# Expert layers with unpadded lists: 32 tiles, 39 masked steps, register addresses

## What was changed

The eight lists now follow one another without padding, so 4,096 rows fill exactly 32 tiles. A tile that holds rows of several experts is worked on once for each of them: 39 steps (`NS`), each a tile and an expert, both read at run time. A step multiplies the whole tile by its expert's weights; the result is added to the tile's rows under a mask that is one where the row belongs to that expert. Turned tiles and results lie in rings of 16, addressed by a register; VectorE zeroes a tile's results when it copies the turned tile. `wcur` holds the first weights and the biases alone, 644 columns; `g2` reads the second weights where they were loaded, at a register address. Gathers and scatters are 32 each; the scatter of tile t waits for step t + 7.

```diff
-NT = 2 * T + E - 1
-NTP = 40
+NT = 2 * T
+NS = NT + E - 1
+NSP = 40
+RING = 16
 WROW = 2 * CH + HK + P
+WCUR = CH + HK + P
...
-        wcur = flat_units(19 * CH, 3 * WROW).rearrange("p (q r) -> p q r", q=3)
+        wcur = flat_units(19 * CH, 3 * WCUR).rearrange("p (q r) -> p q r", q=3)
         hf = flat_units(26 * CH, 2 * CH).rearrange("p (q n) -> p q n", q=2)
-        xg, xgT, yo = (flat_units((28 + z) * CH, CH).rearrange("p (q d) -> p q d", d=P) for z in range(3))
+        xg = flat_units(28 * CH, CH).rearrange("p (q d) -> p q d", d=P)
+        y_plus = flat_units(29 * CH, 2 * P).rearrange("p (q d) -> p q d", d=P)
+        xgT = flat_units(31 * CH, RING * P).rearrange("p (q d) -> p q d", d=P)
+        yo = flat_units(35 * CH, RING * P).rearrange("p (q d) -> p q d", d=P)
...
-            nc.vector.wait_ge(s_route, 8)
+            nc.vector.wait_ge(s_route, 7)
             link(nc.vector.tensor_tensor_scan(inc8.rearrange(flat8), later[:].rearrange(flat8), total, 0.0, ALU.mult,
                                               ALU.add))
-            link(nc.vector.tensor_scalar(n_of.bitcast(I32), inc8[:, :, T - 1], float(P - 1), None, ALU.add))
-            link(nc.vector.tensor_scalar(n_tiles.bitcast(I32), n_of.bitcast(I32), 7, None, ALU.logical_shift_right))
-            link(nc.vector.tensor_copy(n_tiles_f, n_tiles.bitcast(I32)))
-            link(nc.vector.tensor_tensor_scan(tiles_to, ones[:].to_broadcast([P, E]), n_tiles_f, 0.0, ALU.mult, ALU.add))
-            link(nc.vector.tensor_tensor(tiles_from, tiles_to, n_tiles_f, ALU.subtract))
+            n_of = inc8[:, :, T - 1]
+            link(nc.vector.tensor_tensor_scan(ends, ones[:].to_broadcast([P, E]), n_of, 0.0, ALU.mult, ALU.add))
+            link(nc.vector.tensor_tensor(base, ends, n_of, ALU.subtract))
...
-            link(nc.vector.tensor_tensor(cmp8, tiles_to.unsqueeze(1).to_broadcast([P, NTP, E]),
-                                         count[:, 0:NTP].unsqueeze(2).to_broadcast([P, NTP, E]), ALU.is_le))
-            link(nc.vector.tensor_reduce(slot_f, cmp8[:, 0:32], AX_X, ALU.add))
-            link(nc.vector.tensor_reduce(slot_i[:, 0:NTP - 32], cmp8[:, 32:NTP], AX_X, ALU.add))
-            nc.vector.tensor_scalar(expert_of[:, 0:32].bitcast(I32), slot_f, float(E - 1), None, ALU.min)
-            nc.vector.tensor_scalar(expert_of[:, 32:NTP].bitcast(I32), slot_i[:, 0:NTP - 32], float(E - 1), None,
-                                    ALU.min).then_inc(S["expert_ready"], 1)
+            nc.vector.tensor_scalar(steps.bitcast(I32), ends, float(P - 1), None, ALU.add)
+            link(nc.vector.tensor_copy(whole.bitcast(I32), base))
+            nc.vector.tensor_scalar(steps.bitcast(I32), steps.bitcast(I32), 7, None, ALU.logical_shift_right)
+            link(nc.vector.tensor_scalar(whole.bitcast(I32), whole.bitcast(I32), 7, None, ALU.logical_shift_right))
+            link(nc.vector.tensor_tensor(steps, steps.bitcast(I32), whole.bitcast(I32), ALU.subtract))
+            link(nc.vector.tensor_tensor_scan(steps_to, ones[:].to_broadcast([P, E]), steps, 0.0, ALU.mult, ALU.add))
+            link(nc.vector.tensor_tensor(steps, steps_to, steps, ALU.subtract))
+
+            by_step = count[:, 0:NSP].unsqueeze(2).to_broadcast([P, NSP, E])
+
+            def by_expert(v):
+                return v.unsqueeze(1).to_broadcast([P, NSP, E])
+
+            nc.vector.tensor_tensor(begun, by_expert(steps), by_step, ALU.is_le)
+            link(nc.vector.tensor_tensor(ended, by_expert(steps_to), by_step, ALU.is_le))
+            nc.vector.tensor_tensor(is_at, begun, ended, ALU.subtract)
+            link(nc.vector.tensor_reduce(expert_f, ended, AX_X, ALU.add))
+            nc.vector.tensor_scalar(expert_of.bitcast(I32), expert_f, float(E - 1), None, ALU.min
+                                    ).then_inc(S["expert_ready"], 1)
 
             nc.vector.wait_ge(*S("hot_done", 1))
-            token_p, token_n = bank[7][:, 0:NTP], bank[7][:, NTP:2 * NTP]
-            link(nc.vector.tensor_copy(cmp8.rearrange("p j e -> p (j e)")[:, 0:2 * NTP], bank[7][:, 0:2 * NTP]))
-            token_p, token_n = (cmp8.rearrange("p j e -> p (j e)")[:, z * NTP:(z + 1) * NTP] for z in range(2))
-            pad = cmp8.rearrange("p j e -> p (j e)")[:, 2 * NTP:3 * NTP]
-            nc.vector.scalar_tensor_tensor(out=pad, in0=token_n, scalar=0.0, in1=spare[:], op0=ALU.is_equal, op1=ALU.mult)
-            link(nc.vector.scalar_tensor_tensor(out=token_n, in0=token_p, scalar=2.0 * T, in1=token_n, op0=ALU.mult,
-                                                op1=ALU.add))
-            link(nc.vector.scalar_tensor_tensor(out=rows_i.bitcast(I32), in0=token_n, scalar=-1.0, in1=pad, op0=ALU.add,
-                                                op1=ALU.add))
-            nc.vector.tensor_scalar(rows_in.bitcast(I32), rows_i.bitcast(I32), 2 * T * P - 1, None, ALU.bitwise_and
+            link(nc.vector.tensor_copy(token_np, bank[7][:, 0:2 * NT]))
+            link(nc.vector.scalar_tensor_tensor(out=token_np[:, 0:NT], in0=token_np[:, 0:NT], scalar=2.0 * T,
+                                                in1=token_np[:, NT:2 * NT], op0=ALU.mult, op1=ALU.add))
+            nc.vector.tensor_scalar(rows_i.bitcast(I32), token_np[:, 0:NT], -1.0, None, ALU.add
                                     ).then_inc(S["rows_ready"], 1)
+
+            link(nc.vector.tensor_tensor(steps, whole.bitcast(I32), steps, ALU.subtract))
+            for v, to in ((steps, tile_f), (base, from_f), (ends, to_f)):
+                link(nc.vector.tensor_tensor(of_at, is_at, by_expert(v), ALU.mult))
+                link(nc.vector.tensor_reduce(to, of_at, AX_X, ALU.add))
+            link(nc.vector.tensor_tensor(tile_f, tile_f, count[:, 0:NSP], ALU.add))
+            link(nc.vector.tensor_scalar(tile_f, tile_f, float(NT - 1), None, ALU.min))
+            nc.vector.tensor_copy(ring_of.bitcast(I32), tile_f)
+            link(nc.vector.tensor_scalar(pos_f, tile_f, float(P), row_of[:], ALU.mult, ALU.add))
+            nc.vector.tensor_scalar(ring_of.bitcast(I32), ring_of.bitcast(I32), RING - 1, None, ALU.bitwise_and)
+            nc.vector.tensor_tensor(mask, from_f, pos_f, ALU.is_le)
+            link(nc.vector.tensor_tensor(to_f, to_f, pos_f, ALU.is_gt))
+            nc.vector.tensor_tensor(mask, mask, to_f, ALU.mult).then_inc(S["expert_ready"], 1)
...
-                nc.vector.tensor_copy(wcur[:, j % 3, :], experts[:, bass.ds(e, 1), :].squeeze(1)).then_inc(S["w_ready"], 1)
-
-            def tile_in(j):
-                nc.vector.wait_ge(*S("x_turned", j + 1))
-                if j >= 2:
-                    nc.vector.wait_ge(*S("h_done", j - 1))
-                nc.vector.tensor_copy(xgT[:, j % 2, :], bank[4 + j % 2][:, 0:P]).then_inc(S["xt_tile"], 1)
-
-            def tile_out(j):
+                nc.vector.tensor_copy(wcur[:, j % 3, :], experts[:, bass.ds(e, 1), 0:WCUR].squeeze(1)).then_inc(S["w_ready"], 1)
+
+            def tile_in(t):
+                nc.vector.wait_ge(*S("x_turned", t + 1))
+                if t >= RING:
+                    nc.vector.wait_ge(*S("h_done", t - RING + E))
+                    nc.vector.wait_ge(*S(f"put{t % 4}", 16 * ((t - RING) // 4 + 1)))
+                nc.vector.memset(yo[:, t % RING, :], 0.0)
+                nc.vector.tensor_copy(xgT[:, t % RING, :], bank[4 + t % 2][:, 0:P]).then_inc(S["xt_tile"], 1)
+
+            def step_out(j):
+                r = nc.vector.value_load(ring_of[0:1, j:j + 1].bitcast(I32), min_val=0, max_val=RING - 1)
                 nc.vector.wait_ge(*S("y_done", j + 1))
-                if j >= 4:
-                    nc.vector.wait_ge(*S(f"put{j % 4}", 16 * (j // 4)))
-                nc.vector.tensor_tensor(yo[:, j % 4, :], bank[2 + j % 2][:, 0:P], wcur[:, j % 3, 2 * CH + HK:],
-                                        ALU.add).then_inc(S["y_ready"], 1)
+                to = yo[:, bass.ds(r, 1), :].squeeze(1)
+                link(nc.vector.tensor_tensor(y_plus[:, j % 2, :], bank[2 + j % 2][:, 0:P], wcur[:, j % 3, CH + HK:], ALU.add))
+                nc.vector.wait_ge(*S("xt_tile", min(j, NT - 1) + 1))
+                if j:
+                    nc.vector.wait_ge(*S("y_ready", j))
+                nc.vector.scalar_tensor_tensor(out=to, in0=y_plus[:, j % 2, :], scalar=mask[:, j:j + 1], in1=to,
+                                               op0=ALU.mult, op1=ALU.add).then_inc(S["y_ready"], 1)
 
             for j in range(2):
                 fetch(j)
                 tile_in(j)
-            for j in range(NT):
+            nc.vector.wait_ge(*S("expert_ready", 2))
+            for j in range(NS):
+                if j + 2 < NS:
+                    fetch(j + 2)
                 if j + 2 < NT:
-                    fetch(j + 2)
                     tile_in(j + 2)
-                tile_out(j)
+                step_out(j)
...
-            def rows_of(j, rows):
-                return bass.IndirectOffsetOnAxis(ap=rows[:, j:j + 1].bitcast(U32), axis=0)
-
-            def gather(j):
```

(114 more changed lines are left out.)

## The program it belongs to

```python
def _L0_ffn_ref(x, gate_w, gate_b, w1, b1, w2, b2):
    NUM_EXPERTS, TOP_K, D, H = 8, 2, 128, 512
    xf = x.reshape(-1, 128)
    gates = xf @ gate_w.T + gate_b
    weights, indices = jax.lax.top_k(gates, TOP_K)
    weights = jax.nn.softmax(weights, axis=-1)
    out = jnp.zeros_like(xf)
    for e in range(NUM_EXPERTS):
        w_e = jnp.sum(weights * (indices == e), axis=-1, keepdims=True)
        h = jax.nn.gelu(xf @ w1[e] + b1[e], approximate=False)
        out = out + w_e * (h @ w2[e] + b2[e])
    return out.reshape(x.shape)

x = x + 0.5 * _L0_ffn_ref(_layernorm(x), ...)   # expert layer
x = x + _L0_attn_ref(_layernorm(x), ...)        # selective scan and MLP
x = x + 0.5 * _L0_ffn_ref(_layernorm(x), ...)   # expert layer again, same weights
x = x + 0.5 * _L1_ffn_ref(_layernorm(x), ...)   # soft slots
x = x + _L1_attn_ref(_layernorm(x), ...)        # delta attention, two layers
x = x + 0.5 * _L1_ffn_ref(_layernorm(x), ...)   # soft slots again
```

## The kernel as it stood

| | |
|---|---|
| time, median of 3 runs (range) | 902.76 us (901.53 to 903.14) |
| profiled execution: time, span | 902.63 us, 900.9 us |
| busy: PE, PEld, DVE, ACT, POOL | 619.1, 492.3, 558.6, 348.5, 365.3 us |
| gathers, L477, 78 in all | 85.3 us busy, 1,094 ns each |
| scatters, L481, 78 in all | 84.2 us busy, 1,080 ns each |
| weight copies, L396, 78 in all | 61.4 us busy, 787 ns each |

### Its profile

How to read it: one execution, slowest core, us unless ns; L and a number is a source line. 1 busy time by engine, 2 the same in 40 slices (tenths; PEclk the granted TensorE clock), 3 DMA queues, 4 the chain that set the end, 5 groups by cost and what they waited for, 6 DMA issues and landing times.

```text
span 900.9 us, 11056 instructions
## 1 busy us (share of the span) xinstructions
PE 619.1 (69%) x3404; PEld 492.3 (55%) x3404; DVE 558.6 (62%) x1435; ACT 348.5 (39%) x957; POOL 365.3 (41%) x442
## 2 busy tenths in 40 slices
PE   4187776068792677770499996257777768389997
PEld 4176775045572666670377884134444444267787
DVE  5655443848877444446699134988877783499612
ACT  1044443043531344441365523255444534156640
POOL 3167776441560677764500003544444431350000
PEclk9999999559685899995699996658888778679999
DMA  7821111200034111114102000000000000100301
GB/s 206 251 71 48 48 47 45 91 1 0 27 122 156 39 49 46 51 43 146 47 1 75 20 1 0 0 1 0 0 1 1 0 0 1 47 1 1 94 1 47
DMA packets 41104, 41.12 MB, mean 46 GB/s; under 512 B 5108, under 2 KB 30230, under 8 KB 41046
## 3 DMA queue, kind: packets, MB, share of 16 engines
q1 hardware_dynamic: 36054, 30.19, 10.8%
q0 software_dynamic: 4992, 10.23, 3.6%
HBM read 30.05 MB, written 10.35 MB: 45 GB/s over the span
## 4 chain that ended last, share of the span: by engine, by line
PE 33%; DVE 29%; POOL 18%; issue 8%; DMA 6%; ACT 5%; DVEq 0%; SPq 0%; ACTq 0%; POOLq 0%
POOL arena L477 7%; POOL expert_outs L481 7%; DMA arena<-expert_rows,arena 4%; DVE nmax L955 4%; PE bank L1154 3%; PE bank L1125 3%; PE bank L1140 3%; PE bank L494 2%; PE bank L1598 2%; PE bank L1105 2%; DVE XH L282 2%; PE bank L1599 2%; PE bank L1583 2%; PE bank L496 2%; PE bank L495 2%
## 5 line engine op out<-in xcount | busy, mean ns | idle before, releaser
L462 ACT ACTIVATE arena<-bank,arena 128x128 f32<-128x128 f32 x312 | 89.2, 368 | 162.3 <-PE bank L552 162.3
L477 POOL DMA_INDIRECT arena<-expert_rows,arena x78 | 85.3, 1094 | 75.5 <-DVE arena L384 52.4
L396 DVE COPY arena<-arena 128x1156 f32 x78 | 61.4, 787 | 63.4 <-DVE arena L408 52.8
L481 POOL DMA_INDIRECT expert_outs<-arena x78 | 84.2, 1080 | 34.7 <-issue 21.3
L552 PE MATMUL bank<-arena 128*128 128x128 f32 x624 | 86.7, 284 | 1.4 <-DVE arena L396 0.9
L561 PE MATMUL bank<-arena 128*128 128x128 f32 x624 | 82.1, 275 | 0.0
L552 PEld LDWEIGHTS bank<-arena 128*128 128x128 f32 x624 | 78.9, 198 | 2.3 <-DVE arena L396 2.3
L561 PEld LDWEIGHTS bank<-arena 128*128 128x128 f32 x624 | 76.0, 192 | 0.0
L256 POOL TENSOR_SCALAR rs<-mv 128x4 f32<-128x4 f32 x28 | 6.6, 237 | 166.9 <-DVE mv L240 166.9
L544 PE MATMUL bank<-ident,arena 128*128 128x128 f32 x78 | 26.1, 335 | 56.7 <-DMA arena<-expert_rows,arena 55.1
L1019 ACT ACTIVATE arena<-bank,nmax 128x512 f32<-128x512 f32 x64 | 43.5, 690 | 31.5 <-DVE nmax L955 31.5
(11 more groups left out here) (289 smaller groups left out, 1579.7 us busy)
## 6 DMA issues: line engine op xcount, KB each, us to landing
arena<-in_L_ffn_w_dram SPq DMA_DIRECT2D x56, 256.0 KB, 4.5
expert_rows<-XH SPq DMA_DIRECT2D x16, 256.0 KB, 5.2
arena<-expert_outs SPq DMA_DIRECT2D x8, 512.0 KB, 6.5
arena<-expert_rows,arena POOLq DMA_INDIRECT x78, 2.7
expert_outs<-arena POOLq DMA_INDIRECT x78, 2.3
X<-in_L_attn_x_dram SPq DMA_DIRECT2D x4, 256.0 KB, 3.3
arena<-in_L_ffn_b_dram SPq DMA_DIRECT2D x16, 64.0 KB, 5.1
wraw<-in_L_ffn_w_dram SPq DMA_DIRECT2D x4, 256.0 KB, 7.3
```

What stands on the lines that cost most here:

```text
L396: nc.vector.tensor_copy(wcur[:, j % 3, :], experts[:, bass.ds(e, 1), :].squeeze(1)).then_inc(S["w_ready"], 1)
L462: nc.scalar.activation(hf[:, j % 2, m * P:(m + 1) * P], bank[j % 2][:, m * P:(m + 1) * P], ACT.Gelu, bias=wcur[:, j % 3, 2 * CH + m:2 * CH ...
L477: nc.gpsimd.indirect_dma_start(xg[:, j % 4, :], None, xrows[k], rows_of(j, rows_in)).then_inc(S[f"got{j % 4}"], 16)
L481: nc.gpsimd.indirect_dma_start(yrows[k], rows_of(j, rows_i), yo[:, j % 4, :], None).then_inc(S[f"put{j % 4}"], 16)
```

## Measured

| | before | after |
|---|---|---|
| time, median (range), runs | 902.37 us (901.53 to 903.14), 4 | 914.06 us (910.30 to 916.17), 4 |
| profiled execution: time, span | 902.63 us, 900.9 us | 912.20 us, 910.4 us |
| first addition of a step's result, stage 1 / stage 2 | 49.91 / 302.45 us | 52.37 / 312.26 us |
| last step's result starts | 152.66 / 404.68 us | 160.45 / 416.22 us |
| X is updated from the scattered rows | 160.65 / 412.49 us | 168.45 / 424.11 us |

A forecast was written before the change was run, and what follows sets the result against it. VectorE's and TensorE's cost per step was to bound most steps: 39 x 2.8 = 109 us, 2 us more per stage, plus 1.5 us in front, some 3.5 us per stage, 7 us in all: 910 us, range 888 to 945.

The forecast's parts named there:

- forecast step of 2.8 us: Expert stages' step loop: each of 39 steps was taken at 2.8 us, bound by VectorE and TensorE work.
- a loop of 109 us: Step loop of each expert stage: 39 steps at 2.8 us make 109 us, 2 us more per stage.
- The stated way to the other side: Step loops: TensorE and VectorE run ahead and hide loads; 2.55 us steps, 6 us saved per stage, about 891 us.
- the step by engine: Step loop: VectorE about 2.4 us if its second register load hides, 3.2 us if not; TensorE 2.15 us becoming 3.0 us.
- if half of two loads shows: TensorE's step: if half of two 0.83 us register loads shows, 2.15 us becomes 3.0 us.
- a middle guess: Step loop: 2.8 us per step was taken, with VectorE at 2.4 to 3.2 us and TensorE at 3.0 us.
- The weight copy: VectorE's copy in each step: shrinks to 644 of 1,156 columns, from 0.76 us to an estimated 0.42 us.
- The front: Routing chain ahead of each step loop: more operations of the 0.41 us kind add about 1.5 us per stage.
- the mask's operations: Ahead of the step loop: the mask's own operations hide behind the first gather and are not in the 1.5 us.

## Looking back

### Why the prediction was right, and where its argument was thin

The forecast was 910 us, slower; measured were 914.06 us, 12 us more than before. The main cause: each step of the changed kernel needs registers loaded on VectorE and on TensorE, and two of these loads stand one behind the other in a ring of 5.60 us per two steps: a result ends, VectorE loads a register and copies the weights and the turned tile, TensorE loads a register and multiplies, and the next result but one ends. VectorE's load, with 0.84 us idle, stood in the old kernel too; TensorE's, in the 0.87 us up to its first multiplication, is new. That ring, and no longer GpSimd, sets the pace. By place, 4.5 us of the loss lie in front of the two loops and 7.0 us in them; the rest of the kernel ran 2.1 us shorter in the profiled execution. With TensorE's load for the first multiplication moved ahead of its waits, and nothing else, the kernel took 898.2 us (ratio to before 0.9969); with VectorE's load for the weight copy moved ahead alone, 904.3 us.

**What was right.** GpSimd bound the old kernel, and losing seven gathers and seven scatters per stage did not pay because 39 steps of matmuls and VectorE work stayed. The forecast step of 2.8 us and a loop of 109 us stand against 2.80 us in the steady part of the second stage and 109.3 us for its stretch. The first stage's stretch took 113.9 us, so the figure fits one stage and not the other. The stated way to the other side, loads that run ahead and hide, with 891 us, is what moving TensorE's load brought in kind: 898.2 us.

**What was thin: the step by engine.** The forecast summed a step for each engine, 2.4 to 3.2 us on VectorE and up to 3.0 us on TensorE "if half of two loads shows". In fact the load that stands behind the wait for the turned tile, which ends late, shows nearly whole, and the other, which runs while the first multiplications go on, not at all: with the load for the second multiplication left out, and that step's weights taken from fixed addresses, the kernel took 911.8 us. Nor was either engine full: TensorE was busy for 84.62 of 109.3 us. The 2.8 us came from the chain between them; the sum met it by a middle guess, and that is luck in part. The masked multiply-add lies on that chain as well, with 0.16 us idle and 0.35 us of work per result; no run took it out, but the loss was gone with it in place.

**What was mis-sized.** The weight copy was put at 0.42 us, scaled by columns; it took 0.50 us, and 0.73 us in most steps that also had a scatter, so the shorter copy took almost nothing off the ring there (before: 0.76 us). The front, the time up to the first addition of a result, was put at 1.5 us more per stage; it is 2.5 us in the first stage and 2.0 us in the second. In the first stage the mask's operations, forecast to hide behind the first gather, end at 44.1 us and hold back the copies that the first turned tile, at 44.7 us, waits for. TensorE's register load is the other half: with it moved ahead the first addition came at 51.09 us in place of 52.37 us, against 49.91 us in the old kernel.

**What was missed.** Two things, both in the first stage. VectorE's side work for a later stage, which the old kernel absorbed at GpSimd's pace (from the first to the last result 102.8 us in the first stage, 102.2 us in the second), now lies on the ring: the loop of the first stage grew by 5.3 us, that of the second by 1.7 us. No run isolated this; it is read from the chain of waits. It remains with TensorE's load moved: 100.6 us in the first stage against 95.4 us in the second. And TensorE, which waited 2.41 us for that side work, then had half its granted clock (1.2 GHz) for 2.6 us; eight first and eight second multiplications took 1.57 and 1.91 us there in place of 1.15 and 1.06 us, some 1.3 us of the 5.3 us.

The Trainium skill, "DMA: Bandwidth & Descriptors", section "Latency and other measured facts", gives a `tensor_load` a floor of about 600 ns. Here the load itself lasts 0.30 us, below that figure, and with its address arithmetic and the dispatch VectorE stands idle for 0.83 us before the copy, above it.

### What to carry to other kernels

A register load costs by its place in the program: put it ahead of the waits of the instruction that needs it, as soon as the value is known, and here it hid; behind a wait that ends late it stood on the chain from engine to engine. Before taking transfers off the engine that sets the pace, follow one buffer around through all engines and add up that ring: here it was the next bound, and no engine's busy share showed it. When one engine loses the lead, side work that its pace had hidden can come to light.

### What the runs showed of the hardware that was not expected

VectorE's weight copy and GpSimd's scatter slow each other, by their order. In the second stage of the changed kernel the copy of 644 columns took 0.50 us, but 0.70 to 0.74 us whenever it started 0.55 us after a scatter's start (the scatter keeping its 0.98 us); 0.90 us or more after that start it took 0.50 to 0.56 us. With VectorE's register load moved ahead, a scatter that started 0.06 to 0.16 us behind the copy took 1.20 to 1.30 us in place of 0.98, while the copy kept its 0.50. The Trainium skill, "SBUF — State Buffer", section "Who interferes with whom", says that a VectorE copy in one of its two-port modes and GpSimd share a pair of ports, and that whoever issues first holds it for the whole instruction while the other is fully blocked. No run shows the mode of this copy. The trace agrees in so far as the one that came second was mostly the one that paid; but a copy that met a scatter half-way lost about 0.23 us, not the 0.43 us that were left of the scatter, and a copy that started 0.24 us into a scatter lost nothing.

TensorE's granted clock fell to half (1.2 GHz) inside a loop of steps: for 2.6 us in the changed kernel, shortly after a wait of 2.41 us, and for 3.2 us with both loads moved ahead, after waits of 1.34 and 0.60 us. With TensorE's load alone moved it stayed at full (2.4 GHz) from the first to the last result of both loops, though TensorE waited 2.18 us at the same side work.
